# A macaron block on one core: gamma and beta moved to ScalarE's copy of the turned rows, and both ends reordered by token halves

## The diff under test

gamma and beta are no longer folded into weights and bias: ScalarE's copy of the turned rows becomes an Identity activation with scale gamma and bias beta per partition, at all 16 turned tiles. The folded weights, the matmuls of beta and the sum of biases go. At both ends silu works on 256 tokens at a time, and the halves of fc2 are ordered one after the other; TensorE's second turning of h and of u, the output projection and one half of post.fc2.3 change places in the lists.

```diff
--- before.py
+++ after.py
@@ -41,11 +41,10 @@
 FIRST_PARTS = [("k0", 0), ("q0", 0), ("q0", 1), ("k0", 1)]
 
 PE_FIRST = [
-    "warm_up.11", "weights.b1", "first.hT.0", "first.hT.1", "first.fc1.0.0", "first.fc1.1.0", "first.fc1.0.1",
-    "first.fc1.2.0", "first.fc1.1.1", "first.fc1.3.0", "first.fc1.2.1", "first.fc1.3.1", "first.fc2.0.0",
-    "first.fc2.0.1", "first.fc2.1.0", "first.fc2.2.0", "first.fc2.3.0", "first.fc2.1.1", "first.fc2.2.1",
-    "first.fc2.3.1", "warm_up.8", "first.uT.0", "first.k0.0", "first.q0.0", "first.uT.1", "first.q0.1", "first.v.0",
-    "first.k0.1"
+    "warm_up.11", "first.hT.0", "first.fc1.0.0", "first.fc1.1.0", "first.hT.1", "first.fc1.2.0", "first.fc1.3.0",
+    "first.fc1.0.1", "first.fc1.1.1", "first.fc1.2.1", "first.fc1.3.1", "first.fc2.0.0", "first.fc2.1.0",
+    "first.fc2.2.0", "first.fc2.3.0", "first.fc2.0.1", "first.fc2.1.1", "first.fc2.2.1", "first.fc2.3.1",
+    "warm_up.8", "first.uT.0", "first.k0.0", "first.uT.1", "first.q0.0", "first.q0.1", "first.v.0", "first.k0.1"
 ]
 
 PE_START = [
@@ -124,15 +123,16 @@
     (["post.hT@-1"], []),
 ]
 PE_LAST = ([], [
-    "last.bias.0@-1", "post.fc1.0@-2", "post.fc1.1@-2", "post.fc1.2@-2", "last.op.0@-1", "last.op.1@-1",
-    "post.fc1.3@-2", "post.fc2.0@-2", "post.fc2.1@-2", "post.fc2.2@-2", "post.fc2.3@-2", "last.hT.0@-1",
-    "last.fc1.0.0@-1", "last.fc1.1.0@-1", "last.fc1.2.0@-1", "last.fc1.3.0@-1", "last.hT.1@-1", "last.fc1.0.1@-1",
-    "last.fc1.1.1@-1", "last.fc1.2.1@-1", "last.fc1.3.1@-1", "last.fc2.0.0@-1", "last.fc2.0.1@-1", "last.fc2.1.0@-1",
-    "last.fc2.2.0@-1", "last.fc2.1.1@-1", "last.fc2.3.0@-1", "last.fc2.2.1@-1", "last.fc2.3.1@-1"
+    "last.bias.0@-1", "post.fc1.0@-2", "post.fc1.1@-2", "last.op.0@-1", "last.op.1@-1", "post.fc1.2@-2",
+    "post.fc1.3@-2", "post.fc2.0@-2", "post.fc2.1@-2", "post.fc2.2@-2", "post.fc2.3.0@-2", "last.hT.0@-1",
+    "post.fc2.3.1@-2", "last.fc1.0.0@-1", "last.fc1.1.0@-1", "last.fc1.2.0@-1", "last.fc1.3.0@-1", "last.hT.1@-1",
+    "last.fc2.0.0@-1", "last.fc1.0.1@-1", "last.fc1.1.1@-1", "last.fc1.2.1@-1", "last.fc1.3.1@-1", "last.fc2.1.0@-1",
+    "last.fc2.2.0@-1", "last.fc2.3.0@-1", "last.fc2.0.1@-1", "last.fc2.1.1@-1", "last.fc2.2.1@-1", "last.fc2.3.1@-1"
 ])
 ACT_FIRST = [
-    "weights.w1", "first.hT.0", "first.hT.1", "first.fc1.0.1", "first.fc1.1.1", "first.fc1.2.1", "first.fc1.3.1",
-    "first.uT.0", "first.uT.1", "first.k0.0", "first.q0.0", "first.q0.1", "first.v.0", "first.k0.1"
+    "first.hT.0", "first.fc1.0.0", "first.fc1.1.0", "first.hT.1", "first.fc1.2.0", "first.fc1.3.0", "first.fc1.0.1",
+    "first.fc1.1.1", "first.fc1.2.1", "first.fc1.3.1", "first.uT.0", "first.k0.0", "first.uT.1", "first.q0.0",
+    "first.q0.1", "first.v.0", "first.k0.1"
 ]
 ACT_START = [
     ["first.v.1", "first.k.1"],
@@ -207,12 +207,13 @@
     ["post.hT@-1"],
 ]
 ACT_LAST = [
-    "post.fc1.0@-2", "post.fc1.1@-2", "post.fc1.2@-2", "post.fc1.3@-2", "last.hT.0@-1", "last.hT.1@-1",
-    "last.fc1.0.1@-1", "post.store@-2", "last.fc1.1.1@-1", "last.fc1.2.1@-1", "last.fc1.3.1@-1", "last.store.0@-1", "last.store.1@-1"
+    "post.fc1.0@-2", "post.fc1.1@-2", "post.fc1.2@-2", "post.fc1.3@-2", "last.hT.0@-1", "last.fc1.0.0@-1",
+    "last.fc1.1.0@-1", "last.fc1.2.0@-1", "last.fc1.3.0@-1", "last.hT.1@-1", "post.store@-2", "last.fc1.0.1@-1",
+    "last.fc1.1.1@-1", "last.fc1.2.1@-1", "last.fc1.3.1@-1", "last.store.0@-1", "last.store.1@-1"
 ]
 DVE_FIRST = [
     "weights.slots", "first.x_stats.0", "first.x_stats.1", "weights.w1", "first.x_apply.0", "first.x_apply.1",
-    "weights.b1", "weights.w2", "pre.x_stats@1", "first.xr.1", "first.x1.0", "first.x1_stats.0", "first.x1.1",
+    "weights.w2", "pre.x_stats@1", "first.xr.1", "first.x1.0", "first.x1_stats.0", "first.x1.1",
     "first.x1_stats.1", "first.u_apply.0", "first.u_apply.1", "first.k0.0", "first.q0.0", "first.q0.1", "first.k0.1"
 ]
 DVE_START = [
@@ -356,7 +357,6 @@
         w1, w2 = sb("w1", [P, F]), sb("w2", [P, FT, D])
         w1_int, w2_int = sb("w1_int", [P, F], I32), sb("w2_int", [P, FT, D], I32)
         s2_rows = sb("s2_rows", [P, FT, D])
-        w1_whole = sb("w1_whole", [P, F])
 
         wqk = sb("wqk", [P, 4, D])
 
@@ -368,7 +368,7 @@
         s1_col, b1_col = col_consts[:, 0:FT], col_consts[:, FT:2 * FT]
         g_col, be_col = col_consts[:, 2 * FT:2 * FT + 1], col_consts[:, 2 * FT + 1:2 * FT + 2]
         b2_rows, gamma_rows, beta_rows, bo_rows = (rows4[:, i, :] for i in range(4))
-        b1_sum, b2_quarter = sb("b1_sum", [P, FT]), sb("b2_quarter", [P, D])
+        b2_quarter = sb("b2_quarter", [P, D])
         minus_half = sb("minus_half", [P, 2, TT])
 
         class Stage:
@@ -385,6 +385,7 @@
                 self.full, self.free = sem(f"{n}_bank_full"), sem(f"{n}_bank_free")
                 self.mixed = sem(f"{n}_mixed")
                 self.full_a, self.free_a = sem(f"{n}_full_first_half"), sem(f"{n}_free_first_half")
+                self.silu_a = sem(f"{n}_silu_first_half")
                 self.rows, self.rows_by_t, self.res = sem(f"{n}_rows"), sem(f"{n}_rows_by_t"), sem(f"{n}_residual")
 
             def x(self, b):
@@ -461,11 +462,13 @@
                 return pre.free, pre.n_at_edge(f"v.{h}")
             if fill == "q":
                 return q_taken, 1
+            if fill.startswith("fc1") and h == 0:
+                return st.silu_a, int(fill[-1]) + 1
             if st is post and fill.startswith("fc1"):
                 return last_silu, int(fill[-1]) + 1
             if st is post and h == 1:
                 return last_free, ("hT", "fc2").index(fill) + 1
-            if h == 1 or fill.startswith("fc1"):
+            if h == 1:
                 return st.free, len(st.fills) * (0 if st is pre else B - 1) + st.n_at_edge(fill)
             return st.free_a, st.n_at_edge(fill) - (FT if fill != "hT" else 0)
 
@@ -521,8 +524,7 @@
         w1_loaded, w2_loaded = sem("w1_loaded"), sem("w2_loaded")
         wqkv_loaded, wv_loaded, wo_loaded = sem("wqkv_loaded"), sem("wv_loaded"), sem("wo_loaded")
         cols_loaded, rows_loaded = sem("cols_loaded"), sem("rows_loaded")
-        b1_added, b1_link, b1_ready, b2_ready = sem("b1_added"), sem("b1_link"), sem("b1_ready"), sem("b2_ready")
-        w_link, w2_link = sem("w_link"), sem("w2_link")
+        b2_ready, w2_link = sem("b2_ready"), sem("w2_link")
         w1_ready, w2_ready = sem("w1_ready"), sem("w2_ready")
         ident_ready, ident_zero, warm_ready, v_ready = sem("ident_ready"), sem("ident_zero"), sem("warm_ready"), sem("v_ready")
         x_loaded = [sem(f"x_loaded{i}") for i in range(2)]
@@ -653,18 +655,18 @@
                         pe.wait_ge(post.free, len(POST_FILLS) * b + post.n("hT"))
                     else:
                         next_fill(st, b, what)
-                    by_columns(into, w1_whole[:, cols], st.t[:, :]).then_inc(st.full, 1)
+                    by_columns(into, w1[:, cols], st.t[:, :]).then_inc(st.full, 1)
                 elif what.startswith("fc2"):
-                    f = int(what[-1])
+                    f, half = int(what[4]), what[6:]
                     if f == 0 and not (st is post and b == B - 2):
                         next_fill(st, b, "fc2")
                         if st is post and b < B - 3:
 
                             pe.wait_ge(y_done, b + 2)
                     pe.wait_ge(st.free, len(st.fills) * b + st.n(f"fc1.{f}"))
-                    for t in range(TT):
+                    for t in tiles_of(int(half)) if half else range(TT):
                         last = by_tokens(st.bank, st.y[:, f, :], t, w2[:, f, :], f == 0 and t == 0, f == FT - 1 and t == TT - 1)
-                    if f == FT - 1:
+                    if f == FT - 1 and half != "0":
                         last.then_inc(st.full, 1)
 
             def step_scores(b, s):
@@ -766,6 +768,9 @@
                     f = int(what[-1])
                     weights, to = slice(P * f, P * (f + 1)), scores[f // 2][:, f % 2, cols]
                     pe.wait_ge(*emptied(st, h, "hT"))
+                    if h == 1:
+
+                        pe.wait_ge(*emptied(st, 0, what))
                     if st is pre:
                         pe.wait_ge(w1_ready, 1)
                     else:
@@ -774,7 +779,7 @@
                             for j in range(2):
                                 pe.wait_ge(probs_done[i][j], STEPS * B)
                         pe.wait_ge(post.free, len(POST_FILLS) * (b - 1) + post.n(f"fc1.{f}"))
-                    by_columns(to, w1_whole[:, weights], st.t[:, cols]).then_inc(done, 1)
+                    by_columns(to, w1[:, weights], st.t[:, cols]).then_inc(done, 1)
                 elif what.startswith("fc2"):
                     f = int(what[-1])
                     if st is pre:
@@ -795,7 +800,6 @@
                     pe.wait_ge(wqkv_loaded, 16)
 
                     pe.wait_ge(*emptied(pre, 1, "fc1.3"))
-                    pe.wait_ge(b1_ready, 1)
                     pe.wait_ge(*emptied(pre, h, "uT"))
```

(46 more changed lines are left out.)

## The program it belongs to

```python
def ffn(x, gamma, beta, q1, s1, b1, q2, s2, b2):      # 128 -> 512 -> 128
    h = (x - mean(x)) * rsqrt(var(x) + 1e-5) * gamma + beta
    y = silu(h @ ((q1 - 128) * s1) + b1)
    return x + 0.5 * (y @ ((q2 - 128) * s2) + b2)

def attn(x, w_qkv, w_out, b_out, gamma, beta):        # 16 heads of 8
    q, k, v = split((x @ w_qkv).reshape(8, 512, 16, 24))
    w = relu(q k^T / sqrt(8))
    out = (w / (sum(w) + 1e-6)) v
    y = x + out @ w_out + b_out
    return (y - mean(y)) * rsqrt(var(y) + 1e-5) * gamma + beta

x = x + 0.5 * ffn(layernorm(x), ...)
x = x + attn(layernorm(x), ...)
x = x + 0.5 * ffn(layernorm(x), ...)
```

## Where the time went without the edit

| | |
|---|---|
| median of 3 runs | 368.65 us (367.45 to 368.92) |
| profiled execution, its own time | 367.69 us |
| profiled span | 365.6 us |
| TensorE (PE) busy | 354.9 us, 97% |
| VectorE (DVE) busy | 266.4 us, 73% |
| ScalarE (ACT) busy | 226.3 us, 62% |
| GpSimd (POOL) busy | 208.8 us, 57% |
| TensorE busy in 0 to 6, 6 to 21.3, 21.3 to 344.7, 344.7 to 365.6 us | 4.42, 13.33, 320.27, 16.84 us |
| granted TensorE clock | 1.00 |

### Profiler output for the unedited kernel

One profiled execution on the slowest core, in us unless ns is written; L12 is line 12 of the kernel. 1 busy time (PEld: TensorE's weight loads), 2 busy tenths in 40 slices (PEclk: granted clock), 3 DMA queues, 4 the chain that ended last, 5 costly groups with the idle time before them and its releaser, 6 DMA issues.

```text
span 365.6 us, 12667 instructions
## 1 busy us (share of the span) xinstructions
PE 354.9 (97%) x5002; PEld 160.6 (44%) x5002; DVE 266.4 (73%) x666; ACT 226.3 (62%) x416; POOL 208.8 (57%) x440
## 2 busy tenths in 40 slices
PE   7989999999999999999999999999999999999996
PEld 6733523452336523454335533365234543532365
DVE  4766687798597975779576974979667885677773
ACT  3377457757665567746776466755677467688523
POOL 7595055568934897158943689148971581225541
PEclk9999999999999999999999999999999999999999
DMA  7016006400630027000441026200270005400001
GB/s 206 13 32 175 3 0 159 103 3 2 151 98 16 28 57 180 30 4 30 113 122 32 2 58 162 63 12 30 57 178 3 2 30 123 112 29 4 0 4 59
DMA packets 14105, 22.70 MB, mean 62 GB/s; under 512 B 2528, under 2 KB 3808, under 8 KB 14048
## 3 DMA queue, kind: packets, MB, share of 16 engines
q1 hardware_dynamic: 11456, 17.83, 20.1%
q10 hardware_dynamic: 2592, 4.07, 3.4%
HBM read 3.54 MB, written 2.10 MB: 15 GB/s over the span
## 4 chain that ended last, share of the span: by engine, by line
PE 89%; DVE 4%; ACT 3%; issue 2%; DMA 1%; POOL 1%; ACTq 0%; DVEq 0%
PE o_bank L710 32%; PE scores L687 15%; PE pre_bank L634 10%; PE pre_bank L627 10%; PE post_bank L627 9%; PE post_bank L634 6%; PE scores L634 3%; PE pre_bank L620 2%; DVE probs L1260 1%; PE post_bank L620 1%; ACT v_rows L907 1%; DMA pre_x<-in_x_dram 1%; ACT probs L993 1%; PE o_bank L614 1%; ACT y_rows L921 0%
## 5 line engine op out<-in xcount | busy, mean ns | idle before, releaser
L1260 DVE TENSOR_SCALAR probs<-scores 128x512 f32<-128x512 f32 x242 | 154.7, 678 | 65.9 <-PE scores L687 63.3
L993 ACT ACTIVATE probs<-scores 128x512 f32<-128x512 f32 x262 | 141.3, 595 | 58.1 <-PE scores L687 58.1
L710 PE MATMUL o_bank<-probs,v_op 128*32 128x512 f32 x1024 | 135.7, 602 | 0.3 <-DVE probs L1260 0.2
L687 PE MATMUL scores<-q_op,k_op 32*128 32x512 f32 x504 | 70.9, 495 | 1.1 <-ACT probs L993 0.6
L687 PEld LDWEIGHTS scores<-q_op,k_op 32*128 32x128 f32 x504 | 28.8, 181 | 83.1 <-issue 56.6
L710 PEld LDWEIGHTS o_bank<-probs,v_op 128*32 128x32 f32 x1024 | 22.8, 108 | 32.6 <-issue 30.3
L886 ACT ACTIVATE pre_y<-pre_bank,b_sum,col_consts 128x512 f32<-128x512 f32 x28 | 21.8, 779 | 21.0 <-PE pre_bank L634 21.0
L886 ACT ACTIVATE post_y<-post_bank,b_sum,col_consts 128x512 f32<-128x512 f32 x24 | 18.7, 778 | 21.3 <-PE post_bank L634 21.3
L627 PEld LDWEIGHTS post_bank<-w,post_y 128*32 128x32 f32 x960 | 26.6, 110 | 11.8 <-issue 11.0
L627 PE MATMUL post_bank<-w,post_y 128*32 128x128 f32 x960 | 31.1, 273 | 0.0
L1289 POOL TENSOR_SCALAR norm_y_var<-norm_y_mv 128x4 f32<-128x4 f32 x7 | 1.4, 199 | 50.0 <-DVE norm_y_mv L1049 50.0
(11 more groups left out here) (168 smaller groups left out, 435.3 us busy)
## 6 DMA issues: line engine op xcount, KB each, us to landing
k_op<-k_parts SPq DMA_DIRECT2D x62, 128.0 KB, 2.7
q_op<-q_parts SPq DMA_DIRECT2D x62, 128.0 KB, 2.7
out_dram<-o_rows ACTq DMA_DIRECT2D x7, 256.0 KB, 2.0
pre_x<-in_x_dram ACTq DMA_DIRECT2D x6, 256.0 KB, 2.7
w_int<-in_L_ffn_fc_q_dram SPq DMA_DIRECT2D x2, 256.0 KB, 4.1
rows<-in_lines_dram ACTq DMA_DIRECT2D x1, 256.0 KB, 6.8
s_rows<-in_L_ffn_fc_scales_dram SPq DMA_DIRECT2D x1, 256.0 KB, 7.3
wqk<-in_w_qk_dram SPq DMA_DIRECT2D x1, 256.0 KB, 7.4
```

The source lines that it names most:

```text
L687: mm(score_bank(b, s, i, j), k_op[rows, g, P * kt:P * (kt + 1)], q_op[rows, g, :], start=True, stop=True).then_inc(scores_done[i], 1)
L710: last = mm(o_bank[pair][VW * j:VW * (j + 1), :], v_op[:, kt, heads_of(g).start + 2 * j, :], probs[:, s % 2, j, :], start=(odd == 0 and kt ...
L993: activation(probs[:, s % 2, 2 * i + j, :], score_bank(b, s, i, j), ACT.Relu).then_inc(probs_done[i][j], 1)
L1260: v.tensor_scalar(probs[:, s % 2, 2 * i + j, :], score_bank(b, s, i, j), 0.0, None, ALU.max).then_inc(probs_done[i][j], 1)
```

## A guess before measuring

TensorE, busy for 97% of the span, was taken to bound the kernel, so only the two ends could gain: 0.4 us at the start plus 0.2 at the end, 0.6 us in all, giving 368.0 us, range 366.9 to 369.0.

## On the chip

New time over old: 0.9979, so close to no change.

The changed kernel takes 367.47 us (median of 20 runs, 366.95 to 368.69), the kernel before 368.42 us in the same series (20 runs, 367.45 to 369.25). The ratio is 0.9979, 95% interval 0.9970 to 0.9988: faster by 0.2%, about 0.8 us (0.4 to 1.1 by the interval).

A forecast was written before the change was run, and what follows sets the result against it.

The forecast's parts named there:

- The middle: Between the two ends: 14 whole copies, each about 0.18 us dearer on ScalarE, stay hidden behind score and value steps.
- The counter-case of 2.5 us: Whole copies: 14 dearer ones hold TensorE 0.18 us each, 2.5 us together, time 370.6 us; chance of slower 0.06.
- The price of scale and bias per partition: ScalarE's copies of turned rows: should cost what silu costs, 0.78 against 0.61 us at 512 columns, about 0.18 us more.
- The tail: End of the kernel: 0.2 us net expected, up to 0.8 us if the half operations are cheaper.
- The norm chain: End of the kernel: moving the output projection ahead of a third fc1 block brings this chain forward by 0.5 to 0.7 us.
- The turning behind the chain: End of the kernel: TensorE's own queue allows this turning at about 353.2 instead of 353.74.
- The second copy: End: four half silus of about 0.57 us end near 357.2, so it starts later; early fc2.0 fills the gap.
- The start: From the kernel's start to the first scores: they come about 0.4 us earlier.
- the new order around the turning of u: Start: second turning after 8 column matmuls (0.5 us), not 16 (1.07); second copy near 18.45, not 18.88; scores 0.4 us earlier.
- the first ffn by halves: Start: earlier fc1 against second turning (0.4 us) inside its block and copy 0.18 us dearer; fc2 ends about where it did.

## Looking back

### Why the prediction was nearly right, and which step missed

Three stretches of the profiles are used here: the head, from the first statistics of x to the first scores; the tail, from the bias matmul of the last item to the last addition into the output rows; and the middle between them. The dear copies are ScalarE's copies of turned rows with gamma as scale and beta as bias.

**The main cause.** The largest part of the gain that the runs show is the order of work in the tail. With the rest of the change and the tail's lists and silus of before, the kernel took 368.15 us, ratio 0.9999 to the kernel before (0.9984 to 1.0014), and the tail 18.67 us; with the whole change it takes 367.47 us, ratio 0.9979 (0.9970 to 0.9988), and the tail 18.02. So the tail's orders give 0.65 us in the traces. The times agree: by the ratios, from two series and with intervals that overlap a little, they give about 0.7 us, and by the medians against the kernel before in each series 0.95 - 0.39 = 0.56 us. Against the kernel before, whose tail is 18.30 us, 0.28 us is left, as the dear copies take the rest. The largest single part is the output projection of the last item, moved ahead of a fc1 block of the item before it: with that one task put back, the tail is 18.42 instead of 18.02 us. The norm chain behind the projection begins and ends 0.40 us earlier, and with it the next turning.

**The forecast as a whole.** It said 368.0 us, 0.6 us less than before, within 0.5% with a chance of 0.78. Measured: 367.47 us, 0.2% less, by the ratio 0.8 us with an interval from 0.4 to 1.1. That it came so near is in part luck: the start gave less than was forecast, and some 0.4 us of what was measured stands in no step of the forecast.

**The middle: right in its length, not for every copy.** The claim was that 14 whole copies, each 0.18 us dearer, hide behind score and value steps. With gamma and beta moved alone and all orders as before, each copy of the first ffn took 0.79 instead of 0.61 us, and the middle 323.35 us against 323.40. The counter-case of 2.5 us was wrong. One copy was not hidden, though: the first, for item 1, right behind the start. The fc1 that needs it started 4.91 instead of 4.75 us after the first scores. The length is nearly the same because a wait of 0.18 us of TensorE for VectorE near the end of the middle, which only the kernels with plain copies have, is gone; the forecast had neither.

**The price of scale and bias per partition: right.** 0.564 against 0.384 us at 256 columns, 0.790 against 0.613 at 512. The Trainium skill, page "ScalarE: Activation LUTs", section "What ACT_TABLE_LOAD costs", gives about 93 ns for each per-partition operand of an activation; as an estimate by that figure, two make 0.186 us at any width, and the trace agrees with 0.18.

**The tail: right, with one size too large.** 0.2 us net was forecast, 0.28 measured. The norm chain was to come forward by 0.5 to 0.7 us; it came forward by 0.40. The projection had stood 0.58 us behind the end of the transposed rows aT that it reads (347.91 - 347.33), but ahead in the list it still starts 0.15 us behind that end (348.42 - 348.27), with TensorE idle for 0.25 us. The turning behind the chain came 0.40 us earlier (8.66 instead of 9.06 us after the bias matmul), where 0.5 was forecast. The orders are worth 18.30 - 17.65 = 0.65 us (measured with the new orders alone and the folding kept) and the two dear copies take back 18.67 - 18.30 = 0.37 us (measured with gamma and beta moved alone). The second copy stands behind four half silus in ScalarE's queue, as was said: in the changed kernel's chain of waits they take 1.94 us ahead of it.

```profile
355.42 0.68 PE scores L636 x8
...
356.13 1.94 ACT post_y L937 x4
...
358.11 0.42 ACT post_t L932
...
358.57 1.93 PE scores L636 x32
```

With plain copies and everything else in the same order, the tail's chain of waits has no stretch of ScalarE left.

**The start: this step missed.** 0.4 us was forecast, and the head shows 0.10. The step had two claims. The first, that the new order around the turning of u is worth 0.4 us, holds: from that turning to the first scores it takes 21.31 - 16.84 = 4.47 us instead of 21.28 - 16.46 = 4.82, so 0.35. The second, that the first ffn by halves ends about where it did, does not. From the first statistics to the turning of u it takes 16.84 - 3.68 = 13.16 us instead of 16.46 - 3.55 = 12.91. The chain of waits of the changed kernel has the reason:

```profile
7.36 1.07 PE scores L636 x16
8.43 0.37 PE post_bank L765 x2
8.79 2.73 PE scores L636 x48
11.53 1.75 PE pre_bank L629 x64
```

fc1 starts 0.26 us earlier after the statistics (3.68 instead of 3.94 us) and its block, the second turning in it, takes 11.53 - 7.36 = 4.17 instead of 3.66 us. The 0.51 us are the turning, 0.37, and a rest of 0.14. That rest is put down to the fresh start: 16 matmuls after idle time take 1.07 us, while the 64 behind a turning took 3.59 in the kernel before, 0.90 for each 16. The forecast had named the turning and the dear copy, but held them to be paid for by the earlier start, and it had no cost for starting the stream anew. The Trainium skill, page "TensorE: Matmul & The Clock Gate", section "Single matmul latency", has a constant of 166 ns in one bf16 matmul at full clock on top of its columns. As an estimate by that figure, a stream started anew costs 0.166 us once; the trace agrees in size, with 1.07 - 0.90 = 0.17 us for f32 matmuls.

So the start gained 0.10 us in the traces and not 0.4: the u order less 0.25 us for the halves and the dear first copy. With the first ffn and the folding put back and the rest of the change kept, the head was 17.37 us, the tail 17.65, and the kernel took 366.89 us, ratio 0.9968 (0.9952 to 0.9983): in the traces the effects add. How the 0.25 us divide is not shown: with the first ffn put back and the dear copies kept, the head was 17.60 us, but in that execution fc2 waited for its weights.

**What stays open.** The traces of the two kernels show 0.10 + 0.28 = 0.38 us, less than the 0.4 to 1.1 us that the runs give. Something in the move of gamma and beta gives more than its traces show. Three pairs of kernels differ in that move alone. It makes the tail 0.36 to 0.37 us longer in each pair, yet the ratio to the kernel before falls by 0.0009 (all orders as before), 0.0007 (all orders new) and 0.0004 (new orders but for the first ffn). By the medians it falls by 0.56 and 0.22 us in the first two and rises by 0.06 in the third. Each of these numbers is within the noise, but none is the rise of 0.37 us, 0.001, that the tails alone would give. A likely part is the matmuls of beta, which stood between the warm-up and the first turning. In eight profiles the 22 warm-up records took 4.14 to 5.06 us. At 4.14 the matmuls of beta cost the turning nearly nothing: it starts 2.47 us after the statistics, and 2.37 in the changed kernel without them. At 5.06, in the kernel that had only the new orders, they ran from 6.58, the turning at 7.12, and the head was 19.22 us; without them and with both turnings in front, an equally long warm-up left the head at 17.81. That fits the kernel in which gamma and beta alone were moved: it was no slower (ratio 0.9991) although its tail is 0.37 us longer. At 4.68 us, in the kernel with the first ffn and the folding put back, the head was as short as added up, so a warm-up of that length cost nothing. No profile of the kernel before with a long warm-up was taken, so the share of this is argued and not shown.

### What to carry to other kernels

Where a norm chain on other engines sets the next piece of TensorE's work, put its source ahead of independent matmuls that only fill time; here one place in the list was 0.40 us. An operation that got dearer is hidden only where the slack before its reader is larger than the increase; look at the first and last of many like copies, where the pattern around them is another. Here one of 14 cost 0.16 us. Splitting work into halves pays only if the second half's overhead and each fresh start of the matmul stream cost less than the earlier start brings, and the half operations must not stand in the queue ahead of the copy that the next matmuls need. For a gain of some tenths of a per cent, compare stretches that begin and end at named instructions in several profiles: here kernels with the same tail agreed in it within 0.01 us (17.65 twice, 18.67 twice, 18.02 and 18.01), while the times of one kernel spread by 1.3 to 3.1 us.

### What the runs showed that was not expected

- The 22 warm-up records took 4.14 to 5.06 us in the eight profiled executions, with a granted clock of 1.00, the level of 2.4 GHz, in the records throughout. Windows of TensorE from 4.5 to 5.5 us, kernel before and kernel with the orders alone (us, busy and records, granted clock, DMA share, GB/s):

```profile
4.50:5.50 1.00, 1.00 (x11) 1.00 1.00 250
```

```profile
4.50:5.50 1.00, 1.00 (x7) 1.00 1.08 306
```

  In the first the records have already become denser, in the second not yet. The Trainium skill, page "TensorE: Matmul & The Clock Gate", section "What's actually happening", says that the number of slow matmuls at the start varies from run to run; the trace agrees in the density of the records, while its clock column shows nothing of it.
- The two executions with a late landing of q_op at the first change of item (3.50 and 3.43 us in the chain) have a middle that is 0.8 to 0.9 us longer, though TensorE's recorded wait is only 0.4 to 0.5.
- The spread differs from kernel to kernel. With both turnings right behind the warm-up and no matmuls of beta, the runs spread over 1.3 us (11 runs) and 1.4 us (12 runs, 11 of them within 0.42); with the matmuls of beta and one turning in front, 12 runs spread over 3.1 us; the others lie between, with 1.7 to 2.2 us. That the start is the cause is not shown.
